# Layer 1 of a four-layer convolution network: interpolation on VectorE, border clips on ScalarE, a second residual buffer

### What is the reference?

```python
def _deform(x, w_off):
    off = _conv(x, w_off, 1).reshape(B * C, H * W, 2)
    coords = off + grid
    rows = jnp.clip(coords[..., 0], 0, H - 1)
    cols = jnp.clip(coords[..., 1], 0, W - 1)
    r0, r1, c0, c1 = floor(rows), ceil(rows), floor(cols), ceil(cols)
    v_lt, v_rb, v_lb, v_rt = gather(r0, c0), gather(r1, c1), gather(r0, c1), gather(r1, c0)
    fr, fc = rows - r0, cols - c0
    vals_t = fr * (v_rt - v_lt) + v_lt
    vals_b = fr * (v_rb - v_lb) + v_lb
    return (fc * (vals_b - vals_t) + vals_t).reshape(B, C, H, W)

def _L1_conv_ref(x, w_off, w_conv, b_conv):
    return _conv(_deform(x, w_off), w_conv, 1) + b_conv[None, :, None, None]

...
x = x + _L1_conv_ref(_gn(x), L1_conv_w_off, L1_conv_w_conv, L1_conv_b_conv)
```

### What was edited?

GpSimd's three operations on `line` move to VectorE, to the start of `down`. The clips at the border move from VectorE's `finish` to the end of ScalarE's `evict`, as Relu, or as Relu of the negative and a change of sign; the semaphore `clipped` goes, and `split` waits for `picked` of the tile before. The residual gets a second buffer, and its first two steps are fetched before the pair's tiles.

```diff
-    xin = carve(CH)
+    xin = carve(2 * CH).rearrange("p (s f) -> p s f", s=2)
...
         @block.gpsimd
+            def fetch(p, q):
+                m = p * TILES + q
+                if m > 1:
+                    pool.wait_ge(added, m - 1)
+                for k in range(2):
+                    pool.dma_start(xin[k * HP:(k + 1) * HP, q % 2].rearrange("p (j f) -> p j f", j=2),
+                                   x1r[p, k][:, MIX[q]]).then_inc(XIN[q % 2], 16)
...
             for p in range(PAIRS):
+                for q in range(2):
+                    fetch(p, q)
                 for t in range(TILES):
...
                     pool.wait_ge(picked, n + 1)
                     nc.gpsimd.tensor_tensor(corner, corner, across, ALU.subtract)
-                    nc.gpsimd.tensor_tensor(line, line, here, ALU.subtract)
                     pool.drain()
                     pool.wait_ge(sized, n + 1)
                     nc.gpsimd.tensor_tensor(corner, corner, size_x, ALU.mult)
-                    nc.gpsimd.tensor_tensor(line, line, size_x, ALU.mult)
                     pool.drain()
                     nc.gpsimd.tensor_tensor(corner, corner, across, ALU.add)
-                    nc.gpsimd.tensor_tensor(line, line, here, ALU.add)
                     pool.drain().then_inc(u_ready, 1)
-                for q, r in enumerate(MIX):
-                    m = p * TILES + q
-                    if m:
-                        pool.wait_ge(added, m)
-                    for k in range(2):
-                        pool.dma_start(xin[k * HP:(k + 1) * HP].rearrange("p (j f) -> p j f", j=2),
-                                       x1r[p, k][:, r]).then_inc(xread, 16)
+                for q in range(2, TILES):
+                    fetch(p, q)
...
             def finish(p, t):
                 dve.wait_ge(offsets_in, p * TILES + (t + 1))
-                nc.vector.tensor_scalar(tx[:, :, 0:1], tx[:, :, 0:1], 0.0, None, ALU.max)
-                nc.vector.tensor_scalar(tx[:, :, W - 1:W], tx[:, :, W - 1:W], 0.0, None, ALU.min)
-                if t == 0:
-                    nc.vector.tensor_scalar(ty[0:HP, 0:1], ty[0:HP, 0:1], 0.0, None, ALU.max)
-                if t == LAST:
-                    nc.vector.tensor_scalar(ty[HP:P, RO - 1:RO], ty[HP:P, RO - 1:RO], 0.0, None, ALU.min)
-                dve.drain().then_inc(clipped, 1)
                 nc.vector.tensor_reduce(ext, maps[:, s].rearrange("p m f -> p (m f)"), AX.X, ALU.max,
                                         apply_absolute_value=True).then_inc(ext_out, 1)
...
             def down(p, t):
+                here = XT[:, s, 1:1 + RO, 1:1 + W]
+                dve.wait_ge(sized, p * TILES + (t + 1))
+                nc.vector.tensor_tensor(line, line, here, ALU.subtract)
+                dve.drain()
+                nc.vector.tensor_tensor(line, line, views(s)[1], ALU.mult)
+                dve.drain()
+                nc.vector.tensor_tensor(line, line, here, ALU.add)
+                dve.drain()
                 dve.wait_ge(u_ready, p * TILES + (t + 1))
                 nc.vector.tensor_tensor(other, other, line, ALU.subtract)
...
-                    dve.wait_ge(xread, p * (32 * TILES) + 32 * (q + 1))
-                    nc.vector.tensor_tensor(out, out, xin, ALU.add)
+                    dve.wait_ge(XIN[q % 2], p * (16 * TILES) + 32 * (q // 2 + 1))
+                    nc.vector.tensor_tensor(out, out, xin[:, q % 2], ALU.add)
...
             def evict(p, t):
...
+                act.drain()
+                lower = [tx[:, :, 0:1]] + [ty[0:HP, 0:1]] * (t == 0)
+                upper = [tx[:, :, W - 1:W]] + [ty[HP:P, RO - 1:RO]] * (t == LAST)
+                for edge in lower:
+                    nc.scalar.activation(edge, edge, ACT.Relu)
+                for edge in upper:
+                    nc.scalar.activation(edge, edge, ACT.Relu, scale=-1.0)
+                act.drain()
+                for edge in upper:
+                    nc.scalar.activation(edge, edge, ACT.Identity, scale=-1.0)
                 act.drain().then_inc(offsets_in, 1)
...
             def split(p, t):
-                act.wait_ge(clipped, n + 1)
+                if n:
+                    act.wait_ge(picked, n)
```

More of the change, by code:

```diff
@@ L39 @@
 PARTS = 4
-ARENA = 52400
+ARENA = 52700
 def flat(x):
@@ L554, in layer1 @@
         imgs = [held.enter_context(nc.semaphore(f"l1_img{c}")) for c in range(PARTS)]
-        (scaled, wts, zeroed, normed, conved, evicted, offsets_in, clipped, ext_out, far_ready, signed, sized, copied, picked,
-         u_ready, tile_done, y_in, added, summed, std_in, std_ready, xread, st0, st1) = (
+        (scaled, wts, zeroed, normed, conved, evicted, offsets_in, ext_out, far_ready, signed, sized, copied, picked,
+         u_ready, tile_done, y_in, added, summed, std_in, std_ready, xin0, xin1, st0, st1) = (
             held.enter_context(nc.semaphore("l1_" + n)) for n in (
-                "scaled", "wts", "zero", "norm", "conv", "evicted", "offs", "clip", "ext", "far", "signed", "sized", "copied",
-                "picked", "u", "tile", "y", "added", "sum", "stdin", "std", "xin", "st0", "st1"))
+                "scaled", "wts", "zero", "norm", "conv", "evicted", "offs", "ext", "far", "signed", "sized", "copied",
+                "picked", "u", "tile", "y", "added", "sum", "stdin", "std", "x0", "x1", "st0", "st1"))
         block = held.enter_context(nc.Block())
-        ST = (st0, st1)
+        XIN, ST = (xin0, xin1), (st0, st1)
         N_WTS = 16 * (3 * NB + NB + 1)
@@ L597, in _ @@
                     size_x = maps[:, s, COL].rearrange("p (h w) -> p h w", w=W)
-                    here = XT[:, s, 1:1 + RO, 1:1 + W]
-                    corner, across, line = D[:, s, CORNER], D[:, s, ACROSS_Y], D[:, s, ACROSS_X]
+                    corner, across = D[:, s, CORNER], D[:, s, ACROSS_Y]
                     pool.wait_ge(picked, n + 1)
                     nc.gpsimd.tensor_tensor(corner, corner, across, ALU.subtract)
-                    nc.gpsimd.tensor_tensor(line, line, here, ALU.subtract)
                     pool.drain()
@@ L636, in finish @@
                 s = t % 3
-                ty, tx = views(s)
                 dve.wait_ge(offsets_in, p * TILES + (t + 1))
-                nc.vector.tensor_scalar(tx[:, :, 0:1], tx[:, :, 0:1], 0.0, None, ALU.max)
-                nc.vector.tensor_scalar(tx[:, :, W - 1:W], tx[:, :, W - 1:W], 0.0, None, ALU.min)
-                if t == 0:
-                    nc.vector.tensor_scalar(ty[0:HP, 0:1], ty[0:HP, 0:1], 0.0, None, ALU.max)
-                if t == LAST:
-                    nc.vector.tensor_scalar(ty[HP:P, RO - 1:RO], ty[HP:P, RO - 1:RO], 0.0, None, ALU.min)
-                dve.drain().then_inc(clipped, 1)
                 nc.vector.tensor_reduce(ext, maps[:, s].rearrange("p m f -> p (m f)"), AX.X, ALU.max,
@@ L765, in evict @@
                     last.then_inc(evicted, 1)
+                ty, tx = (maps[:, t % 3, m].rearrange("p (h w) -> p h w", w=W) for m in (ROW, COL))
+                act.drain()
[8 more added lines that the diff above has]
+                    nc.scalar.activation(edge, edge, ACT.Identity, scale=-1.0)
                 act.drain().then_inc(offsets_in, 1)
```

### What did one profiled run look like?

How to read it: one execution, slowest core, us unless ns; L and a number is a source line. 1 busy time by engine, 2 the same in 40 slices (tenths; PEclk the granted TensorE clock), 3 DMA queues, 4 the chain that set the end, 5 groups by cost and what they waited for, 6 DMA issues and landing times. The chain is left out here.

```text
span 5660.7 us, 78027 instructions
## 1 busy us (share of the span) xinstructions
PE 4327.4 (76%) x28232; PEld 1667.4 (29%) x28232; DVE 3754.2 (66%) x3299; ACT 2065.5 (36%) x1594; POOL 3062.7 (54%) x1380
## 2 busy tenths in 40 slices
PE   2779765859496896664888888889788898888870
PEld 0233321313132685441222222222222222222220
DVE  8261447565667212872888888888678888888872
ACT  0111143525253342002444444444344444444432
POOL 1000035454545113981777777777567787777770
PEclk9989987979798998786999999998889999999985
DMA  1050423232311555664878878778768888788778
GB/s 69 4 176 1 138 40 69 52 72 50 75 46 42 135 156 140 217 204 114 197 181 187 192 179 203 184 185 200 186 154 201 190 186 205 185 191 198 183 174 356
DMA packets 336522, 836.87 MB, mean 148 GB/s; under 512 B 94856, under 2 KB 127880, under 8 KB 322824
## 3 DMA queue, kind: packets, MB, share of 16 engines
q1 hardware_dynamic: 271240, 672.59, 48.0%
q10 hardware_dynamic: 48256, 92.85, 6.0%
q0 software_dynamic: 16640, 67.12, 4.2%
HBM read 658.17 MB, written 131.60 MB: 140 GB/s over the span
## 5 line engine op out<-in xcount | busy, mean ns | idle before, releaser
L1389 POOL TENSOR_TENSOR arena<-arena 128x1024 f32<-128x1024 f32 x864 | 1888.8, 2206 | 661.8 <-DMA arena<-corners 368.7
L157 PE MATMUL psum<-arena 64*64 64x512 f32 x11520 | 1308.5, 613 | 542.0 <-ACTq L815 191.6
L1688 PE MATMUL psum<-arena 64*64 64x512 f32 x9216 | 1204.5, 645 | 264.3 <-POOL arena L1389 257.8
L1565 ACT ACTIVATE arena<-arena 128x3072 f32 (+1 forms) x288 | 798.2, 2772 | 1321.2 <-PE psum L1688 1176.8
L1481 DVE COPY_PREDICATED arena<-psum,arena 128x3072 f32<-128x3072 uint8 x288 | 1065.6, 3700 | 0.0
L157 PEld LDWEIGHTS psum<-arena 64*64 64x64 f32 x11520 | 457.1, 138 | 1392.5 <-issue 1033.0
L1488 DVE COPY_PREDICATED arena<-psum,arena 128x2048 f32<-128x2048 uint8 x288 | 723.5, 2512 | 69.4 <-issue 48.2
L1688 PEld LDWEIGHTS psum<-arena 64*64 64x64 f32 x9216 | 326.9, 140 | 1096.6 <-issue 1095.6
L1662 PE MATMUL psum<-arena 128*109 (+1 forms) x1152 | 572.5, 629 | 91.2 <-ACT arena L1637 84.4
L1669 PE MATMUL psum<-arena 36*128 36x512 f32 x1152 | 605.8, 648 | 41.1 <-POOLq L1379 25.1
L1521 DVE TENSOR_TENSOR arena<-arena,psum 128x1024 f32<-128x1024 f32 x288 | 351.5, 1221 | 37.4 <-PE psum L1669 4.5
(11 more groups left out here) (147 smaller groups left out, 4160.7 us busy)
## 6 DMA issues: line engine op xcount, KB each, us to landing
arena<-corners SPq DMA_DIRECT2D x3456, 128.0 KB, 5.0
arena<-x SPq DMA_DIRECT2D x48, 1024.0 KB, 15.8
x<-arena ACTq DMA_DIRECT2D x128, 256.0 KB, 4.2
hartley<-arena POOLq DMA_DIRECT2D x64, 512.0 KB, 4.5
arena<-hartley SPq DMA_DIRECT2D x32, 1024.0 KB, 7.6
arena<-arena ACTq DMA_DIRECT2D x192, 144.0 KB
arena<-in_x SPq DMA_DIRECT2D x8, 2048.0 KB, 8.9
arena<-in_x SPq DMA_DIRECT2D x32, 512.0 KB, 4.1
```

What stands on the lines that cost most here:

```text
L157: last = nc.tensor.matmul(out(i, j), weights(i, j, t), source(i, j, t // 3, t % 3), start=(t == 0), stop=(t == K - 1), tile_position=(i * ...
L1389: nc.gpsimd.tensor_tensor(d[:, q], d[:, q], tap[:, m], ALU.mult).then_inc(prod, 1)
L1565: nc.scalar.activation(Dv[:, s, XYP:UP + 1, :, 0:W], shifted(1, ((PW, 3), (PW, RO), (1, W))), ACT.Identity)
L1688: last = nc.tensor.matmul(mixed[e * HP:(e + 1) * HP, p], wd[rows, k], Dv[rows, k % 3, q, e * (RO // 2):(e + 1) * (RO // 2), 0:W], start=st ...
```

### How long did it take before?

| what | value |
|---|---|
| time, median of 3 runs | 5647.7 us (5643.07 to 5647.84) |
| profiled execution, own time | 5662.68 us |
| profiled execution, span in the trace | 5660.7 us |
| mean granted TensorE clock | 0.878 |
| busy PE / DVE / ACT / POOL | 4327.4 / 3754.2 / 2065.5 / 3062.7 us |

### Faster or slower?

New time over old: 0.9942, so faster.

| | before | after |
|---|---|---|
| time, median of 5 runs | 5647.7 us | 5615.0 us (5613.3 to 5619.2) |
| ratio to before | | 0.9942 (95% interval 0.9927 to 0.9957) |
| profiled execution, own time / span | 5662.68 / 5660.7 us | 5619.21 / 5617.2 us |
| busy PE / DVE / ACT / POOL | 4327.4 / 3754.2 / 2065.5 / 3062.7 us | 4322.1 / 3757.8 / 2082.7 / 2818.0 us |
| layer 1, from VectorE's first instruction in it to its first of real work in layer 2 | 1184.8 us | 1153.0 us |

The kernel became 32.7 us faster (5647.7 - 5615.0). In the two profiles layer 1 is 31.8 us shorter; the spans differ by 43.5 us, and the other 11.7 us lie outside layer 1, mostly in layers 2 and 3, which the change does not touch.

A forecast was written before the change was run, and what follows sets the result against it. VectorE was taken to set the pace of layer 1's sampling, a middle tile taking about 22.9 us. Tiles 16 us plus pair ends 26 us minus 4 us at the start gave 38 us, so 5610 us; range 5580 to 5642 us.

The forecast's parts named there:

- Two of six vector operations wait for GpSimd, so a middle tile saves 0.5 us.: VectorE in a middle tile: 2 x 3.3 + 4 x 1.3, about 11.8 us, against 9.9 us; the 2.5 us clip goes.
- The last tile's row clip goes, worth 2 us a pair.: VectorE in a pair's last tile: the row clip disappears, saving 2 us.
- The copy after tile 0 finds GpSimd idle, worth 2 us a pair.: VectorE after tile 0: the copy of 2.21 us no longer meets GpSimd at work, saving 2 us.
- ScalarE's clips delay the first tiles by 3 us, and the tail grows by 1 us.: Tiles of a pair: first ones wait for ScalarE, whose clips add about 1.5 us twice; tail lengthens by 1 us.
- 16 us were forecast: Tiles of layer 1: gains less delays put at 4 us a pair, 16 us in all.
- The pair ends give 7 us in three pairs and 5 us in the last.: Pair ends: residual no longer waits 10.07 us, first store about 10 us earlier; 7 of 10 us remain, 26 us in all.
- The early fetch of the first pair costs 4 us at the start.: Start of layer 1: the early residual shares transfers that TensorE awaits for 65.4 us; 4 us lost.
- The way in which it could have become slower, four of six vector operations waiting and a store that lands no earlier,: Slower case: 4 us more a tile, and store no earlier than the image; about 5700 us, slower given chance 0.08.
- charged the interpolation with 1.9 us a tile: VectorE in a tile: six operations, two blocked by GpSimd, take about 11.8 us against 9.9 us before.
- credited the clip with 2.5 us: VectorE in a tile: the column clip, which waits for a GpSimd operation, goes with its gaps, 2.5 us.

### Why was the prediction right, and where it was not?

The forecast was 5610 us, 38 us less; the kernel took 5615.0 us, 32.7 us less. The main cause of the outcome is the second residual buffer, filled before the tiles. At a pair's end VectorE adds the first residual 0.4 us after its last row interpolation, where it had waited 10.3 to 10.4 us in three pairs. The first store leaves earlier by that, and the eviction that waits for it comes 8.3 to 8.4 us earlier in each of the three. All four pair ends together give 25.9 us, against 4.2 us lost at the start of the layer. With this part alone the kernel took 5630.75 us (0.9969 of before, 0.9957 to 0.9981), and its layer 1 was 25.3 us shorter than before, of the 31.8 us of the whole change. The two other parts together shortened the tiles by only 9.7 us. The medians alone split the gain more evenly, 16 us for the buffer and 16 us for the rest, but executions of one kernel spread over 6 to 29 us.

- **Two of six vector operations wait for GpSimd, so a middle tile saves 0.5 us.** Right: two take 3.23 us, four 1.23 us, and a middle tile went from 22.8 to 22.1 us. The Trainium skill, page "SBUF — State Buffer", section "Who interferes with whom", states that the port pair which VectorE and GpSimd share is an exclusive lock, that issue order decides who blocks, that a vector operation with two inputs in SBUF contends with a GpSimd operation that reads SBUF, and that a tensor_reduce never contends on trn2. The traces agree: 3.23 us against 1.23 us, and a maximum of 2.29 us whether GpSimd works beside it or not.
- **The last tile's row clip goes, worth 2 us a pair.** This step failed: it gave nothing of its own. The 2.1 us of that clip were a wait for GpSimd's second operation, and in its place VectorE's first row interpolation had run unhindered, in 1.22 us. These are VectorE's lines of before in the second pair:

```profile
1200.17 2.11 DVE L644 TENSOR_SCALAR arena<-arena 64x128 f32<-64x128 f32 x1
...
1204.61 1.22 DVE L699 TENSOR_TENSOR arena<-arena 128x1024 f32<-128x1024 f32 x1
```

So this tile had four waits like every middle tile, and with the change it has two. From one picking of neighbours to the next it went from 22.9 to 22.2 us, the 0.7 us that every middle tile saved. A wait that one operation has for GpSimd can spare a later one its own.

- **The copy after tile 0 finds GpSimd idle, worth 2 us a pair.** Right for the copy (2.21 to 0.22 us), but that tile became shorter only in the first and last pair (25.1 to 22.5 us). In the two others it became longer (21.1 and 20.8 to 22.5 us), since GpSimd had there been late with the tile before, and the clip (0.42 and 0.17 us) and the first row operation (1.22 us) had met nothing. Over the four pairs this tile gave 2.1 us, not 8.
- **ScalarE's clips delay the first tiles by 3 us, and the tail grows by 1 us.** The first was 0.6 to 1.0 us, although VectorE's gap after the branch to the first tile of a pair alone grew by 1.1 to 1.5 us, a term that the prediction did not have. The tail, from the picking of the last tile to its last `down`, grew by 1.2 us. With the two steps above, the tiles gave 9.7 us where 16 us were forecast: the copy and the row clip gave 14 us less than forecast, and the smaller delay gave 9 us of that back by luck.
- **The pair ends give 7 us in three pairs and 5 us in the last.** They gave 8.3 to 8.4 us three times and 0.8 us in the last: 25.9 us for 26. That the sum agrees so well is luck, as the last pair's term was mis-sized by 4 us one way and the three others together by 4 us the other. The last pair, in which no image was loading, had waited just 1.2 us for its residual. In the others the store takes 22.7 us from its start to the eviction in the first pair, against 4.7 us in the last; that it shares the transfers with the next image fits this, but no run tried it.
- **The early fetch of the first pair costs 4 us at the start.** It cost 4.2 us (78.3 against 74.0 us), and with that fetch put off until the first offsets were out the start took 74.5 us.
- **The way in which it could have become slower, four of six vector operations waiting and a store that lands no earlier,** did not come about.

What the prediction did not see is how the two moves work on one another. It charged the interpolation with 1.9 us a tile and credited the clip with 2.5 us, as if the two were independent. With the interpolation left on GpSimd and only the clips on ScalarE, beside the new buffer, the kernel took 5519.5 us (0.9772 of before, 0.9755 to 0.9788) and a middle tile 18.1 us: the clips' move alone takes away two of VectorE's four waits. With the clips left on VectorE and the interpolation moved there, it took 5621.5 us and a middle tile 22.7 us: that move also takes away two waits, and pays for them with three operations of 1.3 us. Made together they still take away two. So the interpolation's move, on top of the others, costs about 95 us (5615.0 against 5519.5 us), of which 7.5 us are gaps of VectorE after the branch (54.4 against 46.9 us) and most of the rest is the 4 us a middle tile.

### What carries over to other kernels?

Where two engines exclude each other, add up an engine's own operations and the meetings in a stretch, not its busy time: a tiny operation that meets the other engine loses as much as a large one (2.1 us for a clip of 0.2 us, 2.0 us for an interpolation of 1.23 us), and shifts what comes after it. Two parts of a change that each remove the same waits must be tried apart, as the costlier may hide what the other would bring. A buffer filled before a stage begins pays where the wait stands at the stage's first step; what it takes from the transfers at the start of the layer has to be set against it.

### What did the runs show of the hardware?

- Which of two competing engines waits can hang on 0.05 us. With the interpolation on GpSimd and the clips on ScalarE, VectorE's first row operation started at 863.16 us and took 1.22 us, and GpSimd's second operation at 863.21 us took 3.21 us. The order, hence two waits instead of three, was the same in every middle tile.
- A gap on VectorE after the branch between far and near tiles is 1.0 us in most tiles and 2.4 to 3.5 us in some, and in a given kernel the long gaps come mostly at the same tiles of each pair. The rows, from the waits of the changed kernel and of the one with clips and line on VectorE, are the gap before the first instruction after the branch (us in total, times, longest):

```profile
DVE arena L678 <- issue: 54.4, 32, 3.3
```

```profile
DVE arena L686 <- issue: 32.1, 32, 1.3
```

The 22.3 us between them are why the second kernel's layer 1 was no longer (1148.5 against 1153.0 us) though its middle tiles took 0.5 us more. The Trainium skill, page "Runtime: NRT & Kernel Launch", section "Instruction fetch mechanics", states that a taken branch whose target is not in the instruction window waits for a transfer. No run here shows that this is the cause; it stays open.
